# Part of the second macro's units go ahead of q's projections, and the projection of the values moves into the first stretch of macro 2

### What does this kernel compute?

```python
msg = h_neigh[None, :, :] + E[edge_types]
q = (h_target @ Wq.T + bq).reshape(Bt, H, DH)
k = (msg @ Wk.T + bk).reshape(Bt, Bn, H, DH)
v = (msg @ Wv.T + bv).reshape(Bt, Bn, H, DH)
scores = jnp.einsum('bhd,bnhd->bhn', q, k) / np.sqrt(DH).astype(np.float32)
mask = adjacency[:, None, :] == 0
scores = jnp.where(mask, jnp.float32(-1000000000.0), scores)
attn = jax.nn.softmax(scores, axis=-1)
attn = jnp.where(mask, jnp.float32(0.0), attn)
out = jnp.einsum('bhn,bnhd->bhd', attn, v).reshape(Bt, d)
return out @ Wo.T + bo
# and around it: x = layernorm(x + layer(x, h_neigh, adj, adj, ...))
```

### Which lines change?

TensorE now computes the units of heads 0 and 1 of macro 1 before the projection of q's first group for targets 128 to 511. The projection of q's second group for these targets goes to the bank of unit (1, 0), ps_u[0], in place of ps_s[0]. The projection of the values, with the mask matmul of head 0, stands no longer ahead of the first stretch but inside it, at step 3, behind the scores of heads 2 and 3. It still goes to ps_s[1], so the scores of head 1 wait for ScalarE's copy of it. ScalarE makes that copy between the exps of heads 2 and 3 and those of heads 0 and 1. VectorE takes the maxima of both heads 0 and 1 of macro 1 before it adds the first peaks.

```diff
-            def exp(m):
-                for g in HEADS:
+            def exp(m, heads=HEADS):
+                for g in heads:
...
             act.wait_ge(q_proj, 4)
-            nc.scalar.activation(q_sb[:, 1, P:BT], ps_s[0][:, 0:BT - P], ACT.Identity,
+            nc.scalar.activation(q_sb[:, 1, P:BT], slot(1)[:, 0:BT - P], ACT.Identity,
                                  bias=q_bias(1)).then_inc(q_act, 1)
-            act.wait_ge(v_proj, 1)
-            nc.scalar.activation(v_sb[:], ps_s[1][:].rearrange("p (t d) -> p t d", t=NT), ACT.Copy).then_inc(v_copied, 1)
 
             act.wait_ge(guard_ready, QUAD)
             for p in range(2, MACROS):
-                exp(p - 2)
+                if p == 2:
+                    exp(0, [2, 3])
+                    act.wait_ge(v_proj, 1)
+                    nc.scalar.activation(v_sb[:], ps_s[1][:].rearrange("p (t d) -> p t d", t=NT),
+                                         ACT.Copy).then_inc(v_copied, 1)
+                    exp(0, [0, 1])
+                else:
+                    exp(p - 2)
...
             unit_max(0, range(QUAD))
-            unit_max(1, [0])
+            unit_max(1, [0, 1])
             add_peaks(0)
-            unit_max(1, [1, 2, 3])
+            unit_max(1, [2, 3])
...
                 if m >= 2 and g == 3:
 
+                    if m == 2:
+                        pe.wait_ge(q_act, 3)
...
-                    pe.wait_ge([q_act, v_copied, q_act, q_act][g], [3, 1, 1, 2][g])
-
-            def mask_scores(m):
-                for g in HEADS:
+                    pe.wait_ge([shifted, v_copied, q_act, q_act][g], [1, 1, 1, 2][g])
+
+            def mask_scores(m, heads=HEADS):
+                for g in heads:
...
+            def project_v():
+                pe.wait_ge(vin_in, 16)
+                pe.wait_ge(msg_ready, 1)
+                pe.wait_ge(k_act, 3)
+                for t in range(NT):
+                    last = nc.tensor.matmul(ps_s[1][:, tile(t)], msg[:, tile(t)], vin_sb[:, 0:D], start=True, stop=True)
+                last.then_inc(v_proj, 1)
...
                     if step == 3:
+                        if p == 2:
+                            project_v()
+                            mask_scores(0, [0, 1])
                         banks_free(p - 2, [0, 1])
...
-            pe.wait_ge(qin_in[1], 16)
-            pe.wait_ge(bias_ready, 2)
-            project_q(0, ps_s[3][:, 0:BT - P], slice(P, BT))
             pe.wait_ge(q_act, 1)
             for pair in ([0, 1], [2, 3]):
...
                 if pair[0] == 0:
+                    pe.wait_ge(qin_in[1], 16)
+                    pe.wait_ge(bias_ready, 2)
+                    project_q(0, ps_s[3][:, 0:BT - P], slice(P, BT))
                     pe.wait_ge(consts_ready, 2)
                     turn_peaks(0)
-            pe.wait_ge(shifted, 1)
-            project_q(1, ps_s[0][:, 0:BT - P], slice(P, BT))
-            pe.wait_ge(vin_in, 16)
-            pe.wait_ge(msg_ready, 1)
-            pe.wait_ge(k_act, 3)
-            for t in range(NT):
-                last = nc.tensor.matmul(ps_s[1][:, tile(t)], msg[:, tile(t)], vin_sb[:, 0:D], start=True, stop=True)
-            last.then_inc(v_proj, 1)
-            mask_scores(0)
+            pe.wait_ge(unit_maxed[0], 2)
+            project_q(1, slot(1)[:, 0:BT - P], slice(P, BT))
+            mask_scores(0, [2, 3])
```

### What did one profiled run look like?

How to read it: one execution, slowest core, us unless ns; L and a number is a source line. 1 busy time by engine, 2 the same in 40 slices (tenths; PEclk the granted TensorE clock), 3 DMA queues, 4 the chain that set the end, 5 groups by cost and what they waited for, 6 DMA issues and landing times.

```text
span 48.0 us, 1838 instructions
## 1 busy us (share of the span) xinstructions
PE 41.8 (87%) x709; PEld 30.5 (64%) x709; DVE 33.5 (70%) x116; ACT 31.8 (66%) x65; POOL 29.2 (61%) x34
## 2 busy tenths in 40 slices
PE   3998699999999788999999999999999999988000
PEld 1318575456769286698698697888838678756000
DVE  2403739939905989979999989999524883683830
ACT  0009836591363999969979959889389998483400
POOL 4800086599179797797976938939999990000000
PEclk9999999999999999999999999999999999999999
DMA  0499799995000011010101101100000000003021
GB/s 0 82 339 306 209 361 361 336 375 202 0 0 14 0 8 1 1 15 0 1 1 14 8 1 1 14 1 0 0 0 0 14 0 0 0 0 104 16 58 55
DMA packets 6233, 3.47 MB, mean 72 GB/s; under 512 B 3153, under 2 KB 5841, under 8 KB 6225
## 3 DMA queue, kind: packets, MB, share of 16 engines
q1 hardware_dynamic: 5360, 2.50, 19.7%
q10 hardware_dynamic: 864, 0.85, 5.5%
HBM read 3.08 MB, written 0.26 MB: 70 GB/s over the span
## 4 chain that ended last, share of the span: by engine, by line
PE 67%; DVE 7%; ACT 6%; DMA 6%; POOL 5%; issue 3%; ACTq 0%; DVEq 0%; POOLq 0%
PE ps_s L626 16%; PE ps_u L681 11%; PE ps_u L555 7%; PE ps_u L550 7%; DMA qin_sb<-qin 6%; PE ps_s L547 6%; POOL probs L277 5%; PE ps_s L681 4%; PE ps_s L609 4%; ACT probs L311 2%; PE ps_s L774 2%; DVE y_sb L499 2%; DVE stats L487 2%; PE ps_u L707 1%; PE ps_u L712 1%
## 5 line engine op out<-in xcount | busy, mean ns | idle before, releaser
L436 DVE CUSTOM_DVE_ANT_0 masked<-ps_u,mask_max 128x512 bf16<-128x512 f32 x32 | 20.5, 688 | 4.0 <-issue 1.7
L277 POOL TENSOR_TENSOR probs<-probs,adj_t_sb 128x512 int32<-128x512 int32 x16 | 20.0, 1274 | 3.5 <-ACT probs L311 3.5
L311 ACT ACTIVATE probs<-ps_s 128x512 f32<-128x512 f32 x23 | 12.1, 599 | 3.3 <-PE ps_s L626 3.3
L626 PE MATMUL ps_s<-q_sb,k_sb 32*128 32x128 f32 x160 | 9.2, 283 | 0.0
L626 PEld LDWEIGHTS ps_s<-q_sb,k_sb 32*128 32x128 f32 x160 | 8.3, 186 | 0.2 <-DMA q_sb<-peak 0.2
L681 PE MATMUL ps_u<-probs,v_ones 128*32 128x128 f32 x160 | 5.4, 275 | 0.2 <-POOL probs L277 0.2
L555 PE MATMUL ps_u<-k_hi,q_hi 32*128 32x512 bf16 x24 | 4.7, 379 | 0.5 <-DVE peak L436 0.5
L681 PEld LDWEIGHTS ps_u<-probs,v_ones 128*32 128x32 f32 x160 | 4.1, 109 | 1.0 <-issue 0.6
L455 DVE SCALAR_TENSOR_TENSOR probs<-mask_t,ps_s 128x512 f32<-128x512 bf16 x6 | 4.0, 683 | 1.0 <-ACT ps_s L311 0.9
L555 PE MATMUL ps_u<-k_lo,q_hi 32*128 32x512 bf16 x24 | 4.6, 375 | 0.0
L626 PE MATMUL ps_s<-qs,k_sb 32*128 32x128 f32 x72 | 4.6, 280 | 0.0
(11 more groups left out here) (98 smaller groups left out, 69.9 us busy)
## 6 DMA issues: line engine op xcount, KB each, us to landing
adj_t_sb<-adj_t SPq DMA_DIRECT2D x2, 512.0 KB, 7.4
adj_sb<-adj SPq DMA_DIRECT2D x3, 256.0 KB, 7.2
q_sb<-peak SPq DMA_DIRECT2D x20, 0.5 KB, 2.0
kin_sb<-kin ACTq DMA_DIRECT2D x1, 194.0 KB, 3.1
qin_sb<-qin ACTq DMA_DIRECT2D x1, 192.0 KB, 6.3
qin_sb<-qin SPq DMA_DIRECT2D x1, 129.5 KB, 2.9
kin_sb<-kin ACTq DMA_DIRECT2D x1, 128.0 KB, 3.4
kin_sb<-kin SPq DMA_DIRECT2D x1, 128.0 KB, 3.2
```

Source lines behind the costliest of these rows:

```text
L277: nc.gpsimd.tensor_tensor(p, p, adj_t_sb[:, :, tile(m // 2)], ALU.mult).then_inc(pool_masked, 1)
L311: nc.scalar.activation(to, s, ACT.Exp, scale=SCALE).then_inc(exped, 1)
L436: nc.vector.tensor_tensor_reduce(masked[:, g, :], bank_of(m, g)[:], mask_max[:, m // 2, :], 1.0, FLOOR, ALU.add, ALU.max, to).then_inc(uni ...
L626: last = nc.tensor.matmul(score_bank(m, g)[:, tile(t)], k_sb[strip(g), q, tile(t)], shifted_q[strip(g), :], start=not by_pe(m, g), stop=Tr ...
```

### How long did it take before?

| | |
|---|---|
| time, median of 3 | 50.37 us (49.57 to 51.94) |
| time of the profiled execution | 49.91 us |
| its span | 48.0 us |
| PE busy | 41.8 us (87%) |
| DVE busy | 33.5 us (70%) |
| ACT busy | 31.8 us (66%) |
| POOL busy | 29.2 us (61%) |
| PE busy from 9.38 to 14.02 us | 4.64 of 4.64 us |
| PE busy from 14.02 to 17.00, and from 17.00 to 20.00 us | 2.50 of 2.98 us, 2.82 of 3.00 us |
| PE busy from 20.00 to 33.00 us | 13.00 of 13.00 us |
| granted TensorE clock | 1.00 throughout |

### Faster or slower?

Change in run time: +4.0%.

The changed kernel takes 51.80 us, the median of 4 runs (51.53 to 52.00), against 50.13 us before. The ratio is 1.0405, with a 95% interval of 1.0345 to 1.0466: slower. On a second occasion the same changed kernel took 51.38 us, ratio 1.0283 (1.0217 to 1.0349). An unchanged copy of the kernel before, loaded as a program of its own, took 50.88 us, ratio 1.0178 (1.0081 to 1.0276). Both ratios of the changed kernel lie above that of the copy, but the copy shows that the interval of a single comparison is too narrow. Executions in a disturbed, slower state are left out, except from the 50.13 us (the median of all four, 49.57 to 51.94) and where the text says "of all"; the traces of two experiments (the units alone, the values at step 1) are of such executions, and the second of them has one timing besides.

A forecast was written before the change was run, and what follows sets the result against it. The prediction took TensorE to bound the kernel, almost always busy from about 8.5 to 40 us. The earlier stretch is given back and the first product comes 0.8 us later: 50.37 + 0.8 = 51.2 us, range 50.2 to 52.0 us.

The forecast's parts named there:

- The units ahead gain nothing: Before the first stretch: the units need the half of k that ScalarE finishes at 8.48 us, when TensorE already went on.
- The stretch starts about 0.9 us earlier: First stretch: without the value projection (0.89 us) ahead of it, it starts near 13.05 us in place of 13.96.
- ScalarE's copy ends near 15.9 us and TensorE stands for it: Inside the first stretch: copy ends near 15.9 us, not 14.23; head 1's scores wait and TensorE stands about 0.7 us.
- GpSimd's chain of copy, values and two masks ends last: Ahead of the first product with the values: GpSimd's masking starts near 17.25 us, not 16.44, making the product 0.8 us later.
- The product's time of 19.9 us: First product with the values: TensorE starts it near 19.9 us in place of 19.09, 0.8 us later.
- Only TensorE's gaps can shrink or grow, and the next maxima come 0.7 us later: TensorE's gaps, 0.66 us together, lie between 14 and 20 us; no work goes away; next maxima and exps 0.7 us later.
- No more is added after that, so the sum is 0.8 us: After the product: TensorE has no idle time from 20 to 33 us, nothing catches up; 50.37 + 0.8 = 51.2 us.

The follow-up runs named there:

- the units alone: The changed kernel with the values' projection, ScalarE's copy and the masks put back ahead of the first stretch; 50.43 and 50.60 us, ratio 1.0107.
- the values at step 1: The changed kernel with the values' projection at step 1 of the first stretch, not 3, and ScalarE's copy ahead of all four exps; 51.56 us.

### Why the prediction had the direction right and the size wrong

The prediction said 51.2 us, 0.8 us (1.6%) above before, as the sum of an earlier first stretch and a later first product with the values. Measured were 51.8 us and a ratio of 1.0405 (1.0345 to 1.0466), 1.67 us more; the time lies in its range, but the forecast change is less than half of the measured one. It gave within 2% a chance of 0.53 and slower by over 2%, which came, 0.40.

The main cause of the slowdown is that the projection of the values now stands inside the first stretch. From the stretch's start to the first product it takes 6.86 us in all three traces that have them there with nothing else edited (two of the changed kernel, one of the kernel before with the values alone moved), and about 5.1 us in all three with the values ahead of the stretch (two of the kernel before, one of the changed kernel with the values put back). Of the 1.79 us more (6.86 against 5.07), 1.10 us is work that no longer stands ahead of the stretch, and 0.69 us is loss. With the values alone moved the kernel took 51.20 us (50.98 to 51.46), with the units alone reordered 50.43 and 50.60 us, beside 50.07 us before.

Step by step:

- *The units ahead gain nothing.* Right: with the units alone reordered the kernel was not faster. The sum also took them to cost nothing, and that was wrong. In the new order TensorE idles 0.24 us until ScalarE has the first half of k ready, and q's projection behind the units takes 0.84 us on the chain. In the one trace with the values alone moved, in the old order, there was no such wait and it took 0.65 us, and the stretch started 0.50 us sooner after macro 0's units (5.47 against 5.97 us). The trace of the kernel before hid most of this: there q's projection waited for the load of x and took 0.90 us, so that the next units started 2.33 us after macro 0's and not 1.93, 0.40 us of delay.
- *The stretch starts about 0.9 us earlier.* Right: it starts 5.97 us after macro 0's units in the second trace of the changed kernel, 6.97 before, so 1.00 us. The mask matmul of head 0 leaves as well.
- *ScalarE's copy ends near 15.9 us and TensorE stands for it.* Right: 15.83 us in that trace. TensorE idles 0.47 us, 0.7 was forecast. A copy made twice lengthened the path to the product by 0.51 us and the time by 0.6 us, so this wait is on the path in full.
- *GpSimd's chain of copy, values and two masks ends last.* Wrong. With VectorE forming the values, 1.28 us of GpSimd's work was gone and the product did not come earlier (7.02 us after the stretch's start). TensorE itself arrives last: its wait delays the rest of the first stretch, that delays VectorE's maximum of unit (2, 2), and that delays the second stretch. The product's time of 19.9 us was met (19.86) by luck, because GpSimd ended only 0.16 us ahead of it in the first trace.
- *Only TensorE's gaps can shrink or grow, and the next maxima come 0.7 us later.* Wrong and too small: the second stretch starts 1.02 us later, at 17.99 against 16.97 us. The term left out is that the cut itself costs TensorE work: its busy time from the stretch's start to the product went from 4.41 to 6.11 us, 0.60 us more than the 1.10 us that was moved. Uncut, the seven steps ran in 1.70 us, while scores of heads 0 and 1 overlap with those of heads 2 and 3 and with units in other rows of the array. Cut at step 3, in the second trace, the two parts take about 1.10 us (from 13.00) and 1.09 us (from 15.88), 0.49 more. The matmuls of values and mask between them take about 1.31 us, 1.10 when they stood outside. With the projection two steps earlier the wait for the copy was gone, but the stretch was cut in three, and the product still came 6.71 us after its start. So of 2.27 us that the first stretch grew by, 1.10 is the moved work, 0.49 the lost overlap, 0.21 dearer matmuls and 0.47 the wait. The three last, 1.17 us, are the loss; 0.48 us of it was hidden again in the two pieces behind, most of it in idle time that TensorE had before, which leaves the 0.69 us. The start came 1.00 and not 1.10 us earlier (the 0.50 us of the units' order less the 0.40 us of delay that the trace before had), and that makes 0.79 us at the product.
- *No more is added after that, so the sum is 0.8 us.* This is the step that failed. The product's delay was taken for the whole change of the time. In the second trace of the changed kernel the product came 0.77 us later, but the last output row 0.89 us later; over four executions of it the span was on average 1.18 us longer (49.08 against 47.90 us) and the time 1.41 us (51.38 against 49.97); in the first comparison the time rose by 1.67 us. In the first trace 0.40 us came before the change acts, with the four first matmuls of k's projection at 0.63 us each and not 0.38; in the second trace of the same kernel they took 1.20 us in all and this delay was gone. On the second occasion 0.24 us of the rise lies outside the span. An unchanged copy of the kernel before has the same: 0.24 us more outside the span (2.35 against 2.11 us), and a span 0.55 us longer (48.53 against 47.98). So about 0.9 us of the slowdown is seen in the trace as the change's, and even that rests on one pair of traces that start alike (macro 0's units done at 7.05 and 7.03 us): in the unchanged copy the last row came at 47.07 us, later than the 46.90 of the changed kernel, after a first stretch that began 0.71 us late. For the remaining 0.5 to 0.8 us no cause was found; a scatter between loadings of one and the same program is as large, which was shown, but that it is the cause here is only argued.

The lost overlap fits what the Trainium skill says in "TensorEngine Tiling (Array Packing)", section "Key Properties": a change of the tiling mode drains the engine. The stretch works on 32 rows at a time and the projection on all 128. The traces agree in direction: the same eight matmuls hold the chain for 0.89 us next to other full-size matmuls and for 1.09 us inside the stretch. That draining is the reason was not tested by itself.

### What carries over to other kernels?

Work that fills the whole matmul array is not a free filler in a stretch that lives on matmuls side by side in different rows: price the overlap that the cut destroys (here 0.49 us for a cut at step 3 of 7) and each wait that the filler brings with it, not only its own length. When two chains arrive at a point within 0.2 us, take the second one's time too; naming the wrong one gives the right time by luck and points at the wrong remedy, as the kernel with 1.28 us less of GpSimd's work showed. Where the expected effect is 1 to 2%, run an unchanged copy as a program of its own beside it.

### What did the runs show of the hardware?

The first matmuls of an execution are not equally long each time. These are k's first projection in the changed kernel, in its first and then in its second trace (duration min/median/max in ns):

```profile
L549 PE MATMUL ps_s<-kin_sb x4: 634/634/635, 4.2 to 5.5; 128*128 128x257 f32 x2, 128*128 128x256 f32 x2
```

```profile
L549 PE MATMUL ps_s<-kin_sb x4: 379/380/548, 4.1 to 4.9; 128*128 128x257 f32 x2, 128*128 128x256 f32 x2
```

The granted clock is 1.00, the 2.4 GHz level, in both, in every half microsecond from 3 to 7 us where it was read for the first, so the clock row doesn't show the reason; TensorE had run its warm-up matmuls until about 3.5 us in both. The Trainium skill, "TensorE: Matmul & The Clock Gate", section "Part 1: The HAM clock gate (the "warmup" mystery)", says that the number of slow matmuls at a kernel's start differs from run to run. The durations agree in that they differ from run to run; the granted clock of 1.00 shows no other level beside them.

The kernel before and an unchanged copy of it, each loaded as a program of its own, took 50.07 and 50.88 us beside each other, and the interval of their ratio (1.008 to 1.028) leaves out 1. Part of that is seen in the trace as a later landing of the first adjacency tile (VectorE waited 0.89 us for it).
